# Third feed-forward of an eight-layer kernel: gate, up and down as three products of rounded parts, summed in PSUM by halves of the rows

### Which function is being tuned?

```python
def _L2_ffn_ref(x, gate_w, up_w, down_w, gate_scale, up_scale, down_scale):
    gate = jnp.einsum('bsh,ih->bsi', x, gate_w) * gate_scale
    up = jnp.einsum('bsh,ih->bsi', x, up_w) * up_scale
    inter = jax.nn.silu(gate) * up
    out = jnp.einsum('bsi,hi->bsh', inter, down_w) * down_scale
    return out
...
    x = x + _layernorm(_L2_ffn_ref(_layernorm(x, axis=-1), ...), axis=-1)
```

### Which lines change?

Each operand is split in two tiles of a rounded format (`F32R`): a high part (a copy) and a low part (the difference to it). Each float32 product becomes three products, high by high, high by low and low by high, into the same PSUM bank. ScalarE makes the high parts of the weights chunk by chunk, GpSimd the low ones in the place of the float32 weights; the activations are split by ScalarE and VectorE, their high part in `f` and their low part in `yT`. The jobs are ordered by halves of the rows, and down is summed chunk by chunk: for one half of the rows, four PSUM banks hold the four row tiles while the 11 chunks are added, each one job behind gate and up. The hidden activations live in four slots. For the last four chunks of the second half down is done tile by tile, at the end. The norms of the first half of the rows are placed among the jobs of the second.

```diff
@@ class Chip
     def sb(self, name, shape, dt=F32):
-        return self.ctx.enter_context(self.nc.sbuf_tensor(name, shape, dt))
+        return self.placed(self.ctx, name, shape, dt, "left")
+
+    def placed(self, mem, name, shape, dt, side):
+
+        tile = mem.enter_context(self.nc.sbuf_tensor(name, shape, dt, side=side))
+        size = -(-4 * int(np.prod(shape[1:])) // 32) * 32
+        self.starts[name] = self.nc.sbuf_top if side == "right" else self.nc.sbuf_base - size
+        return tile
+
+    def rounded(self, of, name, shape):
+
+        return self.nc.alloc_sbuf_tensor_at(name, shape, F32R, offset=self.starts[of])
...
@@ class Norms
         self.steps = [[(n, p) for n, p in step if 0 <= p < NT // 2] for step in steps]
+        if by_halves:
+            self.steps = [step for p in (0, 2) for step in ([(0, p)], [(0, p + 1), (1, p)], [(1, p + 1)])]
         self.order = [at for step in self.steps for at in step]
...
-    def scalar(self, act):
+    def scalar(self, act, scaled=0):
 
         for p in range(NT // 2):
-            self.scale(act, 0 if self.last else 1, p)
+            if p >= scaled:
+                self.scale(act, 0 if self.last else 1, p)
...
@@ -554,80 +569,225 @@
     FULL = INTER // P
     REST = INTER - FULL * P
     NM = FULL + 1
+    SLOTS_H = 4
+    LATE = NM - SLOTS_H
     w = chip.take_ahead()
     g, u, dn, sc, cuts, s_w, s_d, s_s = w.g, w.u, w.dn, w.sc, w.cuts, w.s_w, w.s_d, w.s_s
     renorm(chip, add_f)
     s_row, b_row = chip.shared("rows", NT)
     s_f, b_f = chip.shared("f_rows", NT)
-    s_g, s_silu, s_h = (chip.sem("l2f_" + n) for n in ("gate_up", "silu", "hidden"))
+    s_g, s_silu, s_h, s_hh, s_hl = (chip.sem("l2f_" + n) for n in ("gate_up", "silu", "hidden", "hidden_high", "hidden_low"))
+    s_ya, s_yd, s_yl = (chip.sem("l2f_" + n) for n in ("y_high", "first_high", "y_low"))
+    s_wh, s_wl, s_dn = (chip.sem("l2f_" + n) for n in ("w_high", "w_low", "down_read"))
     with ExitStack() as mem:
         def sb(n, shape, dt=F32):
-            return mem.enter_context(nc.sbuf_tensor("l2f_" + n, shape, dt, side=w.side))
-        hT, silu = sb("hT", [P, NM, T]), sb("silu", [P, 2, 512])
+            return chip.placed(mem, "l2f_" + n, shape, dt, w.side)
+        g_high, u_high, dn_high = (sb(n, shape, F32R) for n, shape in
+                                   (("g_high", [P, KC, INTER]), ("u_high", [P, KC, INTER]), ("dn_high", [P, NM, D])))
+        g_low, u_low, dn_low = (chip.rounded("l2f_" + n, f"l2f_{n}_low", shape) for n, shape in
+                                (("g", [P, KC, INTER]), ("u", [P, KC, INTER]), ("dn", [P, NM, D])))
+        hid, hid_high = sb("hid", [P, SLOTS_H, 512]), sb("hid_high", [P, SLOTS_H, 512], F32R)
+        hid_low = chip.rounded("l2f_hid", "l2f_hid_low", [P, SLOTS_H, 512])
+        y_low = chip.rounded("yT", "l2f_y_low", [P, KC, T])
+        f_r = chip.rounded("f", "l2f_y_high", [P, NT, D])
         following = chip.next_weights()
-        norms = stage_norms(chip, (s_f, b_f), lambda t: chip.f[:, t, :], lambda t: t)
-        jobs = [(m, h) for m in range(NM) for h in range(2)]
+        norms = stage_norms(chip, (s_f, b_f), lambda t: chip.f[:, t, :], lambda t: t, by_halves=True)
+        jobs = [(h, m) for h in range(2) for m in range(NM)]
+
+        def rows_of(m):
+            return P if m < FULL else REST
+
+        def cols_of(m):
+            return slice(m * P, m * P + rows_of(m))
+
+        def y_high(h, c):
+
+            return f_r[:, 4 * h:4 * h + 4, c * P:(c + 1) * P]
+
+        def y_part(tile, h, c):
+            return tile[:, c, 512 * h:512 * h + 512]
+
+        def wait_y_high(engine, h, c):
+
+            if h == 0 and c == 1:
+                engine.wait_ge(s_yd, 2)
+            else:
+                engine.wait_ge(s_ya, 4 + c if h else (1, 0, 2, 3)[c])
+
+        def wait_w_high(engine, m, k):
+
+            if m == 0 and k == 0:
+                engine.wait_ge(s_yd, 1)
+            else:
+                engine.wait_ge(s_wh, 3 * m + k)
+
+        def wait_loaded(engine, m, k):
+            if k == 2:
+                engine.wait_ge(s_d, 32)
+            else:
+                engine.wait_ge(s_w[max(i for i in range(3) if cuts[i] <= m * P)], 32)
+
+        def weight(m, k, which):
+
+            M = rows_of(m)
+            if k == 2:
+                return ((dn, dn_high, dn_low)[which])[0:M, m, :]
+            return ((g, g_high, g_low), (u, u_high, u_low))[k][which][:, :, cols_of(m)]
+
+        def read_downs(n):
+
+            return n + 1 if n < NM - 1 else n
+
         with nc.Block() as block:
             @block.tensor
             def _(pe):
-                for n, (m, h) in enumerate(jobs):
-                    M = P if m < FULL else REST
-                    for i in range(3):
-                        if h == 0 and m * P == cuts[i]:
-                            pe.wait_ge(s_w[i], 32)
-                    if n >= 3:
-
-                        pe.wait_ge(s_h, n - 2)
-                    for k, wt in enumerate((g, u)):
-                        for c in range(KC):
-                            mm = nc.tensor.matmul(ps[0:M, 2 * (n % 3) + k, :], wt[:, c, m * P:m * P + M],
-                                                  yT[:, c, 512 * h:512 * h + 512], start=c == 0, stop=c == KC - 1)
+                def gate_up(n):
+                    h, m = jobs[n]
+                    M = rows_of(m)
+                    if n >= 2:
+
+                        pe.wait_ge(s_h, n - 1)
+                    for k, (w_high, w_low) in enumerate(((g_high, g_low), (u_high, u_low))):
+                        for part in range(3):
+                            for c in range(KC):
+                                if part == 0:
+                                    if c == 0 and h == 0:
+                                        wait_w_high(pe, m, k)
+                                    if m == 0 and k == 0:
+                                        wait_y_high(pe, h, c)
+                                elif part == 1 and m == 0 and k == 0:
+                                    pe.wait_ge(s_yl, 4 * h + c + 1)
+                                elif part == 2 and c == 0 and h == 0:
+                                    pe.wait_ge(s_wl, 3 * m + k + 1)
+                                mm = nc.tensor.matmul(ps[0:M, 2 * (n % 2) + k, :],
+                                                      (w_low if part == 2 else w_high)[:, c, cols_of(m)],
+                                                      y_part(y_low, h, c) if part == 1 else y_high(h, c),
+                                                      start=part == 0 and c == 0, stop=part == 2 and c == KC - 1)
                     mm.then_inc(s_g, 1)
-                pe.wait_ge(s_d, 32)
-                pe.wait_ge(s_h, len(jobs))
-                for t in range(NT):
-                    if t >= 2:
-                        pe.wait_ge(s_f, b_f + t - 1)
-                    for m in range(NM):
-                        M = P if m < FULL else REST
-                        mm = nc.tensor.matmul(ps[:, 6 + t % 2, :], hT[0:M, m, t * P:(t + 1) * P], dn[0:M, m, :],
-                                              start=m == 0, stop=m == NM - 1)
+
+                def down(n, t):
+
+                    h, m = jobs[n]
+                    M = rows_of(m)
+                    q = slice(t * P, (t + 1) * P)
+                    for part, (a, b) in enumerate(((hid_high, dn_high), (hid_high, dn_low), (hid_low, dn_high))):
+                        mm = nc.tensor.matmul(ps[:, 4 + t, :], a[0:M, n % SLOTS_H, q], b[0:M, m, :],
+                                              start=m == 0 and part == 0, stop=m == NM - 1 and part == 2)
+                    return mm
+
+                def all_down(n):
+                    h, m = jobs[n]
+                    pe.wait_ge(s_hl, n + 1)
+                    if h == 0:
+                        pe.wait_ge(s_wl, 3 * m + 3)
+                    for t in range(4):
+                        if h == 1 and m == 0:
+                            pe.wait_ge(s_f, b_f + t + 1)
+                        mm = down(n, t)
+                        if m == NM - 1:
+                            mm.then_inc(s_row, 1)
+                    if m < NM - 1:
+                        mm.then_inc(s_dn, 1)
+
+                for n in range(2 * NM):
+                    gate_up(n)
+                    if 0 < n <= NM + LATE:
+                        all_down(n - 1)
+                all_down(NM + LATE)
+                for t in range(4):
+                    for n in range(NM + LATE + 1, 2 * NM):
+                        pe.wait_ge(s_hl, n + 1)
+                        mm = down(n, t)
                     mm.then_inc(s_row, 1)
                 norms.tensor(pe)
 
             @block.scalar
             def _(act):
+                def cast_y(h, c):
+                    nc.scalar.copy(y_high(h, c), y_part(yT, h, c).rearrange("p (t q) -> p t q", q=P)).then_inc(s_ya, 1)
+
+                def cast_w(m):
+                    for k in range(3):
```

(94 more changed lines are left out.)

### What does the profiler show before the change?

How to read it: one execution, slowest core, us unless ns; L and a number is a source line. 1 busy time by engine, 2 the same in 40 slices (tenths; PEclk the granted TensorE clock), 3 DMA queues, 4 the chain that set the end, 5 groups by cost and what they waited for, 6 DMA issues and landing times. The chain is left out here.

```text
span 2513.5 us, 34232 instructions
## 1 busy us (share of the span) xinstructions
PE 2244.6 (89%) x12704; PEld 1306.0 (52%) x12704; DVE 1355.8 (54%) x1952; ACT 1235.9 (49%) x2101; POOL 597.1 (24%) x499
## 2 busy tenths in 40 slices
PE   5898999999999797999999967799999998999767
PEld 3566777777777584344444423333444434444444
DVE  2564545555555334478999835247999922112353
ACT  4463555566655422127888851026888852100431
POOL 1474555556565401230000012100000000000210
PEclk9898999999999898989999967998999998999878
DMA  2881111111111231050011001610212031000000
GB/s 75 233 266 52 47 56 53 55 47 54 55 50 47 69 114 44 12 146 20 21 24 35 2 3 65 154 55 1 52 27 52 2 124 31 1 0 0 1 30 34
DMA packets 82933, 138.72 MB, mean 55 GB/s; under 512 B 31209, under 2 KB 41193, under 8 KB 82818
## 3 DMA queue, kind: packets, MB, share of 16 engines
q1 hardware_dynamic: 82818, 137.14, 18.7%
HBM read 95.69 MB, written 41.03 MB: 54 GB/s over the span
## 5 line engine op out<-in xcount | busy, mean ns | idle before, releaser
L2374 POOL TENSOR_TENSOR l0a_p_low<-yT,l0a_p_high 128x1024 fp32r<-128x1024 f32 (+7 forms) x256 | 386.1, 1536 | 281.7 <-ACT l0a_p_high L2402 281.7
L198 POOL TENSOR_TENSOR applied<-prepared,neghalf 128x2 f32<-128x2 f32 x64 | 50.7, 792 | 1410.7 <-DVE prepared L160 1410.7
L1644 DVE TENSOR_REDUCE l2a_mx<-ps 128x2 f32<-128x1024 f32 x256 | 310.4, 1224 | 65.3 <-PE ps L1458 64.7
L1644 DVE TENSOR_REDUCE l1a_mx<-ps 128x2 f32<-128x1024 f32 x256 | 310.1, 1224 | 39.4 <-PE ps L1458 38.7
L2435 DVE TENSOR_REDUCE l0a_mx<-ps 128x1 f32<-128x512 f32 (+3 forms) x384 | 203.7, 554 | 235.9 <-PE ps L2281 145.0
L1599 ACT ACTIVATE l1a_prob<-ps 128x512 f32<-128x512 f32 x512 | 278.3, 596 | 75.4 <-PE ps L1477 57.1
L1599 ACT ACTIVATE l2a_prob<-ps 128x512 f32<-128x512 f32 x512 | 278.3, 596 | 70.2 <-PE ps L1477 51.1
L2391 ACT ACTIVATE yT<-ps 128x1024 f32<-128x1024 f32 (+7 forms) x256 | 166.3, 650 | 187.2 <-PE ps L2303 124.3
L2402 ACT CAST l0a_p_high<-yT 128x1024 fp32r<-128x1024 f32 (+7 forms) x256 | 172.6, 674 | 7.1
L1494 PE MATMUL ps<-l1a_prob,l1a_vext 128*32 128x256 f32 x2048 | 167.0, 406 | 0.0
L1494 PE MATMUL ps<-l2a_prob,l2a_vext 128*32 128x256 f32 x2048 | 164.9, 401 | 0.1
(11 more groups left out here) (308 smaller groups left out, 3899.0 us busy)
## 6 DMA issues: line engine op xcount, KB each, us to landing
l0a_q<-l0a_q SPq DMA_DIRECT2D x32, 512.0 KB, 3.3
l0q_woh<-in_l0a_wo SPq DMA_DIRECT2D x16, 512.0 KB, 5.3
l0a_q<-f SPq DMA_DIRECT2D x32, 256.0 KB, 4.8
l0a_q<-l0q_q_pe SPq DMA_DIRECT2D x32, 256.0 KB, 3.7
l0a_recip_rows<-l0a_recip_row SPq DMA_DIRECT2D x32, 256.0 KB, 3.3
l0a_o<-l0a_o_pair SPq DMA_DIRECT2D x16, 512.0 KB, 2.8
yT<-l0a_o SPq DMA_DIRECT2D x16, 512.0 KB, 3.3
l2a_k<-l2a_k_parts SPq DMA_DIRECT2D x16, 256.0 KB, 4.5
```

The lines of the kernel that those rows point to most:

```text
L1644: nc.vector.tensor_reduce(mx[:, u % 2, :, p, t, c], banks(("pair", m)), AX.X, ALU.max).then_inc(s_red, 1)
L2374: nc.gpsimd.tensor_tensor(p_low[:, j % 4, P * j:T], prob[:, j % 4, P * j:T], p_high[:, j % 4, P * j:T], ALU.subtract).then_inc(s_pl, 1)
```

### How long did it take before?

| | before |
|---|---|
| median of 3 runs | 2521.07 us (2519.38 to 2527.55) |
| profiled execution | 2515.31 us |
| its span, first to last instruction | 2513.5 us |
| mean granted TensorE clock | 0.936 |
| PE busy | 2244.6 us (89%) |
| DVE busy | 1355.8 us (54%) |
| ACT busy | 1235.9 us (49%) |
| POOL busy | 597.1 us (24%) |

### What was expected?

The prediction took TensorE's product stream to bound the feed-forward: 51 us removed, less 3 for waits, 3 for slow clock and 1 for the tail, gives 44 us, from 2521 to 2477 us, between 2467 and 2492.

### What happened to the run time?

Run time went down by 1.5%.

| | before | after |
|---|---|---|
| median | 2520.23 us (4 runs, 2518.12 to 2527.55) | 2484.05 us (4 runs, 2479.40 to 2486.70) |
| ratio | | 0.9849, 95% interval 0.9824 to 0.9874 |
| profiled execution, span | 2513.5 us | 2482.2 us |
| mean granted TensorE clock | 0.936 | 0.929 |
| POOL busy | 597.1 us | 641.8 us |

The account below looks back on a forecast made before the run.

Parts of the forecast that it names:

- TensorE bounds the stage, without gaps: Feed-forward, first gate product to last down product: TensorE runs without a real gap, 264 products in 231 us, 0.875 us each.
- 51 us removed: Feed-forward product stream: 792 rounded products at 0.227 us take 180 us in place of 231 us.
- 3 us of waits and 3 us of slow clock at the start: Feed-forward start: splitting activations on DVE, 0.69 us a pass, loses some 3 us; slow clock after the stall, 3 us more.
- A chunk's splitting is hidden: Middle of the feed-forward: ACT, DVE and POOL passes all fit within TensorE's 8.2 us for a chunk's 36 products.
- The tail grows by at most 1 us: Last product to next stage's first: 14.5 us stay or grow by 1 us, as two pairs of norms queue on DVE.
- The sum: Whole kernel: 51 - 3 - 3 - 1 = 44 us of gain, from 2521 to 2477 us.
- The way to a slower kernel: Stream of short products: waits halve the clock, 792 products at 0.45 us take 356 us, kernel about 2650 us; slower 0.03.

### Why was the prediction right, and which of its terms missed?

**The outcome and its cause.** The kernel went from 2520 to 2484 us, ratio 0.9849 (0.9824 to 0.9874). The main cause is the price of the products. Before, the 88 down products, two instructions each, started over 75.2 us (2248.4 to 2323.6, 175 steps of 0.430 us): 0.859 us for a float32 product of 512 columns. A product of rounded parts takes 0.232 us, so three take 0.695 us. 264 x (0.859 - 0.695) = 43 us; a start that loses 8.5 us instead of 3 takes 5.5 us from it, and a wait of 1.6 us ahead of the first down product is gone. 39 us arrive at the next layer: the feed-forward took 245.8 us before and 206.9 us after. With the new order but float32 products the kernel took 2516.48 us beside 2515.95 us for the kernel before (ratio 0.9992, 0.9977 to 1.0007), so reordering alone gives nothing that can be measured; three products in the old order were not run. With one of the three products left out everywhere the feed-forward shrank by 57.5 us, 0.218 us for each of 264 products, so TensorE's stream sets its length. The Trainium skill, in "FP8 and Floating Point Precision", section "TensorE Precision Notes", says that true float32 takes four passes through the array, over high and low parts. The trace is near that, 0.859 us is 3.7 times 0.232 us. The change makes three of the four and leaves out low by low.

**TensorE bounds the stage, without gaps: right.** The prediction took the stage as one stream of products. After the change TensorE was busy 178.75 of 179.00 us from 2112 to 2291 us. Before it there was one gap that the prediction passed over, 1.65 us ahead of the first down product; it lies inside the 231 us that the prediction started from, so the sum is not changed by it.

**51 us removed: the right mechanism, one size off.** The prediction priced a rounded product at 0.227 us, from the first attention's output product, where three take 0.68 us. In this stage four take 0.93 us, 0.232 each. Over 792 products the 0.005 us are 4 us less gain. Why the same kind of product has two paces in one kernel at the same full clock was not settled.

**3 us of waits and 3 us of slow clock at the start: too small.** The working behind the 3 us of waits (passes done at 4.2 us, products through at 1.8 us) gives 2.4 us, rounded up. The prediction priced the DVE passes that split the activations at 0.69 us, from a place in the first attention where POOL was idle. Here POOL subtracts the weights at the same time, and a pass took 1.70 us; TensorE waited for each, and the granted clock stayed at half, 1.2 GHz, until 13.2 us after the stage's start. Twenty products were started in 13.2 us, which would take 4.6 us at the steady pace: 8.5 us lost, not 6. With POOL held until those passes were done, the four took 2.49 us instead of 6.81, the full clock came after 6 us, and the stage was 5.1 us shorter (one execution). The Trainium skill, "SBUF — State Buffer", section "Who interferes with whom", says that a DVE instruction with two inputs in SBUF contends with a GpSimd instruction that reads SBUF, and that the port pair they share is a lock. The trace agrees that passes with two such inputs slow each other: DVE 1.70 against 0.62 us from one to the next, POOL 1.68 against 1.25 us. Strictly one behind the other a pair would take 0.62 + 1.25 = 1.87 us, so a small part still overlapped. DVE's multiplication with one of its inputs in PSUM took 0.75 us with POOL busy (at 2119.2 us) and without (at 2186.5 us).

**A chunk's splitting is hidden: right, though closer than said.** DVE's low part of the hidden activations also took 1.6 us instead of 0.69 while POOL worked, but a chunk of 36 products takes TensorE 8.3 us. With two products for each, 2.9 us of waits appeared, 2.07 of them ahead of the stage's first down product.

**The tail grows by at most 1 us: right.** From the start of the last product to the next layer it took 14.8 us before (2323.6 to 2338.4; the prediction had 14.5) and 14.6 us after. It does not grow because the norms of the first half of the rows run among the jobs: with them put behind the last job, it was 19.2 us.

**The sum.** The prediction had 44 us of gain; the stage gave 38.9. The pace took 4 us of the difference, the start 2.5 us, and the tail gave back 1 us. The two sizes that were missed lie on the same side. The kernel ended 7 us above the 2477 us forecast, inside the range: 5 us of it are the stage's, and the other 2 us are within what the layers that nothing was done to vary by. The way to a slower kernel, a half clock through the whole stream, did not happen: after the first 13.2 us the granted clock was 1.00 to the end of the stream. Its mechanism is real in small: with one product of three left out everywhere, TensorE waited 2.07 us once, 15 us after the stage's start, and the twelve products after the wait took 4.5 us instead of 2.8, at a mean granted clock of 0.62.

### What carries over to other kernels?

Price a product by the spacing of such products in the trace, with fresh weights, and not by its length in the record; a few nanoseconds count when there are 792. Take the durations of helper passes from a stretch where the same neighbours are busy: DVE and POOL passes with two SBUF inputs slow each other. Where the first products of a stage wait for a split, keep the other engine off until it is done: here that gave 3.6 us of shorter waits and 1.5 us of an earlier full clock.

### What did the runs show of the hardware that was not expected?

- A DVE subtraction of two SBUF tiles of 128x512 took 0.69 us with POOL idle and about 1.7 us with POOL doing the same kind of work; POOL's rose from 1.29 us to between 1.72 and 1.77 us.
- Removing the waits between single products at the start moved the rise of the clock from 13.2 to 6.3 us after the stage's start. A single wait of 2.07 us later in a stream, with one product of three left out, was followed by twelve products at a mean granted clock of 0.62.
- Rounded products with fresh weights ran at 0.227 us in the first attention and 0.232 us here, at the same granted clock of 1.00; the reason stays open.
- Unchanged layers ahead of the stage took between 2089.2 and 2098.6 us in six profiled executions. The spans before and after differed by 7.6 us less than their stages did, 6.0 us of it ahead of the stage and 1.6 us behind it.
